# A gated attention layer and its 4-bit feed-forward in one program block: the last pair's chain is placed inside the feed-forward's first chunk

## The diff under test

Both blocks become one function with one block. The draining step 16 is reordered and step 17 goes: its last output products are placed at the end of step 16, and its squared norms, inverse norm, residual and statistics are placed inside units 0 to 3 of the first chunk. Step 16 makes the input tiles 0 to 4, the first chunk makes tiles 5 to 15. In the first chunk the gate and up products rotate through two PSUM banks, not four, since the other two hold the chain and the transposes. The second normalisation and the scaling of the down weights are on GpSimd, not VectorE; the scales of the down weights are loaded ahead of step 15's small transfers. Buffers of the feed-forward lie over those that only the attention uses.

```diff
+        xn2_more = sb("xn2_more", [P, 2, N])
+        xn2 = [xn2_more[:, 0, :], xn2_more[:, 1, :], ctx_raw[:, 0, :], ctx_raw[:, 1, :]]
...
+        d_scale = sb("d_scale", [P, IT, N], F16)
+
+
+        with ExitStack() as attention_only:
+            def at(name, shape, dt=F32):
+                return attention_only.enter_context(nc.sbuf_tensor(name, shape, dt))
...
+        wd_lo = sb("wd_lo", [P, IT, N], F32R)
+        sb("between", [P, 4 * N + 4 * O - IT * N // 2])
...
+        y_bank = drain_ring
+        gu_bank = [dve_pair[:, 0, :], dve_pair[:, 1, :], small[0][:, :], small[1][:, :]]
...
+        def xT_bank(k):
+
+            return drain_ring[k % 4] if k < 2 * TPC else small[1][:, :]
...
+            sp.dma_start(d_scale[:, :, :].rearrange("p g n -> p (g n)"),
+                         matrices[2][1].rearrange("g n -> (g n)").partition_broadcast(P)).then_inc(d_scale_in, 16)
             step(PAIRS - 1, 1, True, True, True, more=False)
...
+            def ffn_normalised(k):
+
+                if k >= 4:
+                    pool.wait_ge(xT_mm, k - 3)
+                pool.tensor_scalar(xn2[k % 4], xall[:, k, :], ln2_work[:, k, 0:1], ln2_work[:, k, 6:7],
+                                   ALU.subtract, ALU.mult).then_inc(xn2_ready, 1)
+
+            def scale_down(k):
+
+                w = width(k)
+                if k >= 2:
+                    pool.wait_ge(d_lo, k - 1)
+                pool.tensor_tensor(wd[0:w, k % 2, :], d_int[0:w, k, :], d_scale[0:w, k, :], ALU.mult).then_inc(d_scaled, 1)
...
+
             second_moments(0)
+            ffn_normalised(0)
+            ffn_normalised(1)
             step(PAIRS - 1, 1, True, False)
+            pool.wait_ge(ct_mm, PAIRS)
+            ffn_normalised(2)
+            ffn_normalised(3)
             second_moments(1)
+            ffn_normalised(4)
+            ffn_normalised(5)
+            ffn_normalised(6)
             step(PAIRS, 0, True, False)
-            second_moments(2)
-            step(PAIRS + 1, 1, True, False)
-            second_moments(3)
+            ffn_normalised(7)
+            pool.wait_ge(q_mm, 4 * PAIRS)
+            pool.wait_ge(w_int, PAIRS - 2)
+            pool.wait_ge(d_scale_in, 16)
+            scale_down(0)
+            scale_down(1)
+            for it in range(IT):
+                if it == 0:
+                    ffn_normalised(8)
+                    ffn_normalised(9)
+                    second_moments(2)
+                if it == 1:
+                    step(PAIRS + 1, 1, True, False)
+                if it:
+                    low_part(0, it - 1, True)
+                if 2 <= it <= 6:
+                    ffn_normalised(8 + it)
+                if it == 5:
+                    second_moments(3)
+                if it == 7:
+                    ffn_normalised(15)
+                if it + 2 < IT:
+                    scale_down(it + 2)
+            low_part(0, IT - 1, True)
...
-                    outputs()
-                    transposed(0, 2)
                     denominators()
-                    context()
                     act.wait_ge(scales_in, 32)
                     act.activation(s_rows, s_rows16, ACT.Copy, scale=1.0 / XSCALE).then_inc(s_cast, 1)
-                    transposed(2, 3)
+                    outputs()
+                    transposed(0)
+                    transposed(1)
+                    context()
+                    transposed(2)
+                    squared_norms()
                     act.wait_ge(sT_mm, 1)
                     sT = drain_ring[3]
                     act.activation(scale_T[:, 0:IT - 1, :].rearrange("p i s -> p (i s)"), sT[:, 0:(IT - 1) * 8],
                                    ACT.Copy).then_inc(sT_ready, 1)
                     act.activation(scale_T[0:width(IT - 1), IT - 1, :], sT[0:width(IT - 1), (IT - 1) * 8:IT * 8],
                                    ACT.Copy).then_inc(sT_ready, 1)
-                    transposed(3, 6)
-                    squared_norms()
-                    transposed(6, 12)
+                    transposed(3)
+                    transposed(4)
                     return
                 if drain:
+                    act.wait_ge(yn_ready, r - 1)
                     outputs()
-                    transposed(12, 14)
+                    transposed(5)
+                    transposed(6)
+                    transposed(7)
                     squared_norms()
-                    transposed(14, 16)
                     return
                 if not last:
...
+                    if first and it == 0:
+                        step(PAIRS + 1, PAIRS // 2, 1, False, False, True, drain=True)
+                    if first and it:
+                        high_down(it - 1)
+                    if before:
+                        high_part(*before)
+                    if first and 1 <= it <= TPC * 2:
+                        transposed(2 * TPC - 1 + it)
+                    if evacuate:
...
+            def last_output(t):
+
+                if t == 0:
+                    pe.wait_ge(m_evac, PAIRS)
+                    pe.wait_ge(ss_evac, PAIRS - 1)
+                pe.wait_ge(q_norm, 4 * (PAIRS - 1) + t + 1)
+                for b in range(2):
+                    last = pe.matmul(small[1][half(b), :], fold[:, b * OT + t, :], eq[:, (PAIRS - 1) % 2, t, b, :],
+                                     start=(t == 0), stop=(t == OT - 1))
+                if t == OT - 1:
+                    last.then_inc(f_mm, 1)
+
+            def last_squared_norms():
+                pe.wait_ge(y_evac, 2 * PAIRS)
+                for q in range(4):
+                    last = pe.matmul(small[1][32 * q:32 * q + 32, 0:P], batch_sum[:, :], ysq[:, q * P:(q + 1) * P],
+                                     start=True, stop=True)
+                last.then_inc(ss_mm, 1)
+
+            def last_inverse_norm():
+                pe.wait_ge(rn_gathered, 32 * PAIRS)
+                pe.wait_ge(yn_ready, PAIRS - 1)
+                pe.matmul(small[0][:, :], spread_batch[0:C, :], rn_rows[0:C, :], start=True, stop=True).then_inc(rn_mm, 1)
+
             def step(p, i, par, project, combine, residual, drain=False):
...
-                        ffn_input(9)
-                        spread_reciprocals(3)
-                        ffn_input(10, 11)
-                        spread_inverse_norm()
-                    else:
-                        ffn_input(12, 13)
-                        squared_norms()
-                        ffn_input(14)
-                        spread_inverse_norm()
-                        ffn_input(15)
+                    ffn_input(0)
+                    ffn_input(1)
+                    context(0)
+                    context(1)
+                    spread_reciprocals(0)
+                    context(2)
+                    context(3)
+                    spread_reciprocals(1)
+                    ffn_input(2)
+                    squared_norms()
+                    spread_reciprocals(2)
+                    scales_transposed()
+                    fold_context()
+                    ffn_input(3)
+                    spread_reciprocals(3)
+                    ffn_input(4)
+                    last_output(0)
+                    last_output(1)
+                    last_output(2)
+                    last_output(3)
+                    spread_inverse_norm()
...
+            def gate_up(j, it, job, first):
+
+                n, w, (g, m) = IT * j + it, width(it), divmod(job, 2)
+                if first and it == 0 and job == 0:
+                    pe.wait_ge(w_int, PAIRS - 2)
+                    pe.wait_ge(xT_lo_ready, TPC)
+                ring = 2 if first else 4
+                if job < ring:
+                    if not (first and it == 0):
+                        pe.wait_ge(acc_done, 6 * n + 1 - ring + job)
+                elif job < ring + 2:
+                    pe.wait_ge(s0_done, 2 * n + job - ring + 1)
+                else:
+                    pe.wait_ge(acc_done, 6 * n + job - ring - 1)
+                lhsT = w_gu[:, m, g, it * P:it * P + w]
+                rows = bass.ds(j * CHUNK, CHUNK)
+                pe.matmul(gu_bank[job % ring][0:w, :], lhsT, xT_hi[:, g, rows], start=True, stop=False)
+                pe.matmul(gu_bank[job % ring][0:w, :], lhsT, xT_lo[:, g, rows], start=False, stop=True).then_inc(gu_mm, 1)
...
+                    pe.wait_ge(in_hi_ready, n + 1)
+                    if first:
+                        pe.wait_ge(d_lo, it + 1)
+                        if it == 0:
+                            pe.wait_ge(xT_lo_ready, 2 * TPC)
...
+            def rest_of_attention(it, job):
+
+                if it == 0 and job in (1, 3, 5):
+                    ffn_input(5 + job // 2)
+                if it == 0 and job == 6:
+                    last_squared_norms()
+                if 1 <= it <= 2 * TPC and job == 3:
+                    ffn_input(2 * TPC - 1 + it)
+                if it == 3 and job == 1:
+                    last_inverse_norm()
+
```

(136 more changed lines are left out.)

434 lines of the change are left out of this document (139 added, 295 removed).

## The program it belongs to

```python
def xattn(q, k, v, Wq, Wk, Wv, Wo, bo, g):
    b = q.shape[0]
    qh = jnp.einsum('bcn,oc->bon', q, Wq).reshape(b, HEADS, DIM_HEAD, -1)
    kh = jnp.einsum('bcn,oc->bon', k, Wk).reshape(b, HEADS, DIM_HEAD, -1)
    vh = jnp.einsum('bcn,oc->bon', v, Wv).reshape(b, HEADS, DIM_HEAD, -1)
    qh = jax.nn.softmax(qh, axis=-2) * SCALE
    kh = jax.nn.softmax(kh, axis=-1)
    context = jnp.einsum('bhdn,bhen->bhde', kh, vh)
    out = jnp.einsum('bhde,bhdn->bhen', context, qh).reshape(b, HIDDEN, -1)
    out = jnp.einsum('bcn,oc->bon', out, Wo) + bo[None, :, None]
    norm = jnp.maximum(jnp.sqrt(jnp.sum(out * out, axis=1, keepdims=True)), 1e-12)
    return out / norm * g * np.sqrt(DIM)

def ffn(x2, Wg, Wu, Wd):          # the dequantised matrices: (q - (zero + 1)) * scale
    gate, up = x2 @ Wg, x2 @ Wu
    return ((gate * sigmoid(gate) * up) @ Wd).astype(float16)

x = x + tanh(g_xattn[0]) * xattn(layernorm(x), ctx, ctx, ...)
x = x + tanh(g_ffn[0]) * ffn(layernorm(x), ...)
```

## Where the time went without the edit

| | |
|---|---|
| median of the runs | 774.67 us (772.31 to 774.99) |
| the profiled execution: its time, its span | 776.33 us, 774.5 us |
| PE (TensorE matmul) busy | 710.8 us, 92% |
| DVE (VectorE) busy | 594.3 us, 77% |
| ACT (ScalarE) busy | 429.8 us, 55% |
| POOL (GpSimd) busy | 179.4 us, 23% |
| 420 to 430 us: PE busy, granted clock | 8.46 us, 1.00 |
| 450 to 460 us | 5.84 us, 0.50 |
| 470 to 480 us | 1.42 us, 0.59 |
| 480 to 490 us | 5.90 us, 0.56 |
| 490 to 500 us | 9.08 us, 1.00 |

### One profiled run, no edit

One profiled execution on the slowest core, in us unless ns is written; L12 is line 12 of the kernel. 1 busy time (PEld: TensorE's weight loads), 2 busy tenths in 40 slices (PEclk: granted clock), 3 DMA queues, 4 the chain that ended last, 5 costly groups with the idle time before them and its releaser, 6 DMA issues. The chain is left out here.

```text
span 774.5 us, 14824 instructions
## 1 busy us (share of the span) xinstructions
PE 710.8 (92%) x5063; PEld 378.8 (49%) x5063; DVE 594.3 (77%) x806; ACT 429.8 (55%) x764; POOL 179.4 (23%) x317
## 2 busy tenths in 40 slices
PE   4679999999999999999998762899999999999997
PEld 3435554555445544555455421355554555555555
DVE  6356888887888788788877462899988778877885
ACT  3656776777667766786666411444454444334333
POOL 5221222222222132213231022111111111222221
PEclk9699999999999999999999956899999999999999
DMA  3003302331233102220200000200001000000101
GB/s 104 28 6 85 85 14 85 87 85 34 59 87 83 53 25 73 71 67 10 73 19 5 7 2 1 74 1 1 1 1 41 15 0 19 35 0 0 41 14 54
DMA packets 29196, 29.90 MB, mean 39 GB/s; under 512 B 18628, under 2 KB 18756, under 8 KB 29036
## 3 DMA queue, kind: packets, MB, share of 16 engines
q1 hardware_dynamic: 26972, 28.85, 13.4%
q10 hardware_dynamic: 2192, 0.66, 0.3%
HBM read 23.49 MB, written 4.23 MB: 36 GB/s over the span
## 5 line engine op out<-in xcount | busy, mean ns | idle before, releaser
L1306 DVE SCALAR_TENSOR_TENSOR acc<-ffn_bank,scale_T,acc 128x512 f32<-128x512 f32 (+1 forms) x264 | 186.6, 748 | 39.0 <-PE ffn_bank L1259 34.1
L1258 PE MATMUL ffn_bank<-ek,w_gu 128*128 (+3 forms) x352 | 138.0, 392 | 2.3 <-PEq L90 1.8
L1259 PE MATMUL ffn_bank<-ekT,w_gu 128*128 (+3 forms) x352 | 134.4, 382 | 0.0
L990 DVE TENSOR_TENSOR eq<-eq,pair 128x1024 f32<-128x1024 f32 x64 | 78.1, 1221 | 53.7 <-PE pair L744 53.7
L1166 POOL TENSOR_TENSOR in_lo<-inter,in_hi 128x512 fp32r<-128x512 f32 (+1 forms) x44 | 56.4, 1282 | 229.3 <-ACT in_hi L1205 229.3
L1198 ACT ACTIVATE act_gate<-acc 128x512 f32<-128x512 f32 (+1 forms) x44 | 27.7, 631 | 144.3 <-DVE acc L1306 144.3
L484 ACT ACTIVATE ek<-pair,kneg 128x512 f32<-128x512 f32 x128 | 86.7, 686 | 8.5 <-DVE kneg L985 8.4
L1275 PE MATMUL ffn_bank<-wd_hi,in_hi 128*128 128x512 f32 (+1 forms) x176 | 86.7, 531 | 0.4 <-DVE wd_lo L1339 0.4
L1275 PE MATMUL ffn_bank<-wd_lo,in_hi 128*128 128x512 f32 (+1 forms) x176 | 86.7, 531 | 0.0
L982 DVE TENSOR_REDUCE qmax<-pair 128x16 f32<-128x1024 f32 x64 | 77.6, 1213 | 11.7 <-PE pair L625 11.5
L1258 PEld LDWEIGHTS ffn_bank<-ek,w_gu 128*128 128x128 bf16 (+1 forms) x352 | 34.9, 99 | 91.2 <-issue 48.8
(11 more groups left out here) (138 smaller groups left out, 1156.4 us busy)
## 6 DMA issues: line engine op xcount, KB each, us to landing
xall<-in_x SPq DMA_DIRECT2D x16, 256.0 KB, 2.7
ctx_raw<-in_ctx SPq DMA_DIRECT2D x16, 256.0 KB, 2.9
out_x<-xall SPq DMA_DIRECT2D x16, 256.0 KB, 2.0
zero<-zeros_plus SPq DMA_DIRECT2D x8, 344.0 KB, 5.4
packed<-in_L_ffn_gate_qweight SPq DMA_DIRECT2D x4, 688.0 KB
packed<-in_L_ffn_up_qweight SPq DMA_DIRECT2D x4, 688.0 KB
packed<-in_L_ffn_down_qweight SPq DMA_DIRECT2D x10, 256.0 KB
d_scale<-in_L_ffn_down_scales SPq DMA_DIRECT2D x1, 1408.0 KB, 6.0
```

The lines of the kernel that those rows point to most:

```text
L990: dve.tensor_tensor(e, e, dve_pair[:, :, :], ALU.mult).then_inc(q_norm, 1)
L1258: pe.matmul(gu_bank[job % 4][0:w, :], lhsT, xT_hi[:, g, rows], start=True, stop=False)
L1259: pe.matmul(gu_bank[job % 4][0:w, :], lhsT, xT_lo[:, g, rows], start=False, stop=True).then_inc(gu_mm, 1)
L1306: dve.scalar_tensor_tensor(out=acc[0:w, it % 3, m, :], in0=gu_bank[job % 4][0:w, :], scalar=scale_T[0:w, it, 4 * m + g:4 * m + g + 1], in1 ...
```

## On the chip

The kernel now needs 2.3% less time.

The changed kernel takes 756.0 us (755.8 to 756.2) against 774.53 us of the kernel before in the same comparison: 18.5 us less, a ratio of 0.9766 with a 95% interval of 0.9747 to 0.9785. The profiled executions differ by 20.5 us in their spans (774.5 and 754.0), since that of the kernel before ran 1.8 us above its median (776.33 us) and that of the changed one at 755.80 us.

What follows compares the result with a forecast made beforehand. It took TensorE to set the end from the feed-forward's first product on, after a drain no engine fills. It summed 774.7 - 34 + 13 = 753.7, so 753 us, with 743 to 763 to hold 8 times in 10.

Steps and rivals of the forecast that it cites:

- the return in the first chunk: First feed-forward chunk: added tiles, scalings and bank waits were forecast to give 13 us back.
- The drain, forecast to end near 451: End of attention: first gate product forecast near 451 us instead of 485.18, 34 us earlier.
- the 12.8 that were carried over: Draining step: 12.8 us from the denominators' evacuation to the first spread product, taken from the earlier trace, putting it near 438.
- where 13 were reckoned: From first spread product near 438 to first gate product near 451: four normalisations, a norms' transfer wait, last output products.
- The chunk, forecast at 79 us for 66, 13 more: First feed-forward chunk: about 79 us where it takes about 66 now, 13 us back.
- Should be waited for by nobody: First chunk: the last norm, residual and statistics go on beside full engines, with nobody waiting for them.
- In steady state that fits: First chunk, two banks: each product waits for the eviction two before; at 0.67 us, with down products between, that fits.
- Units of 7.2 to 7.6 us: First chunk: units of 7.2 to 7.6 us, about 79 us for the chunk.
- the eleven tiles were counted at 0.63 us of TensorE each: First chunk: eleven input tiles add 0.63 us of TensorE and 0.68 us of VectorE each, about 7 us on either.
- The way to slower, 785 us,: First chunk: two banks put 88 products in series at about 1.25 us each; chunk 110 us, 44 more, kernel 785 us.

## Review

### Why the prediction was right, and where it was not

The time before was 774.5 us, forecast were 753 us (743 to 763), measured 756.0. Direction, size and cause hold; the return in the first chunk was priced too low, and two statements about it were wrong. (The first chunk of the feed-forward has eleven units, each of 128 inner columns, the last of 96.)

*The cause.* The kernel is faster because the draining of the attention no longer stands alone ahead of the feed-forward: the first gate product comes at 450.0 us and not at 485.2. Two parts were undone alone. The larger is the last pair's chain (squared norms, transfer, power, transfer, residual), whose waits now pass beside gate and up products: with it put back ahead of the chunk the first product came at 461.4, 11.4 us later, and the kernel took 763.2 us, 7.2 more (an unknown share of it clock, as one of the four executions took 758.5 at a higher granted clock). With the denominators put back behind the output products the first product came 3.6 us later and the kernel took 761.0 us, 5.0 more, 1.2 of them because the clock fell in unit 2. So 15.0 of the 35.2 us are shown by experiments. The other 20.2 are read from the traces and not undone one by one. Some 7.3 lie between the last output products and the first gate product (19.7 us in the kernel before, 12.4 with only the chain put back), mainly the last tile, which was made there behind the last statistics. Some 12.9 lie ahead of that, where tiles 5 to 11 and second moments left the drain; 3.0 of these are the last output products at full and not at half clock.

*The drain, forecast to end near 451.* Right to a microsecond, though two of its terms erred against each other. The denominators' evacuation ended at 425.7 (forecast 425.5), but from there to the first spread product passed 9.4 us, not the 12.8 that were carried over. Of these 3.4 us, 1.3 lie ahead of VectorE's reciprocals: in the kernel before it did input tiles ahead of them (they began 5.5 us after the evacuation), and now they begin as soon as the transfer is in (4.3 us). The other 2.1 lie behind them (7.3 us, now 5.2), where TensorE had transposes and other products ahead of the spread product and now waits for its transfer. The rest took 14.9 us where 13 were reckoned: TensorE's order has 3.7 us of context products between the first and the second spread product, and VectorE waited 3.1 us for the second.

*The chunk, forecast at 79 us for 66, 13 more.* It was 83.3 for 68.8, 14.6 more. Both lengths were set too low, by 4.3 and 2.8 us, and their difference by 1.6. On the other side the drain gave 35.2 us for 34, so the sum of 21 us met the 20.5 us between the profiled spans by errors that nearly cancel, which is luck. The medians differ by only 18.5 us: the rows came from a run of the kernel before that lay 1.8 us above its median. That makes most of the 3 us between 753 and 756.0; 0.7 more is the rounding of 753.7 to 753.

*"Should be waited for by nobody": wrong.* The forecast said this of the last norm, residual and statistics. But in unit 2 VectorE waited 3.2 us for a low part that stood behind the last pair's inverse norm in GpSimd's order. With those two exchanged unit 2 took 7.34 us, not 9.65, and the kernel 753.4 us, 2.6 less than the changed one. The chain cost another 1.7 us in units 3 and 4 (8.33 and 7.82 us for a steady 7.22).

*"In steady state that fits": wrong.* The argument was that each product waits for the eviction two before it, and that an eviction of 0.67 us, with the down products between, is over by then. The 0.67 us is the mean of all of VectorE's operations; the evictions themselves took 0.75. And by the traces they do not come evenly: the product of gate and up, the low part of the weights and the tile's low part (0.68 us each) stand between them, and with two banks TensorE waits behind them. In the kernel before, two banks alone took a steady unit from 6.36 to 6.80 us, unit 10 from 6.24 to 7.59, and the kernel from 774.7 to 783.6. The changed kernel shows the same 6.80 in unit 9, which has no tile, and 7.60 in unit 10. That gives the banks 0.44 us for each of units 3 to 9 and 1.4 for unit 10, 4.4 of the 14.6 us, before what they cost in units 0 to 2. The Trainium skill says in "Perfetto Trace Analysis", under Optimizing Tensor Performance, that independent groups of matmuls should rotate through different PSUM banks so that one's evacuation overlaps the next's matmuls; two banks do rotate, and by these numbers rotation over two is not yet enough where the evacuating engine has other work between.

*Units of 7.2 to 7.6 us.* This was the forecast, and it is right for the steady ones (7.22 to 7.28), but for a wrong reason in part: the eleven tiles were counted at 0.63 us of TensorE each, and a tile costs 0.42 (7.22 with tiles, 6.80 without), because it falls partly into time that two banks leave idle. The banks, counted as nothing, make up for it.

*The account of the 14.6 us by unit.* These are differences to the kernel before, with the prices of the runs that changed one thing. Units 0 and 1: 3.4 (banks, tiles 5 to 8 and the chain together, not separated). Unit 2: 2.4, against 2.3 that went with the wait for GpSimd. Units 3 to 9: 3.1 for banks, 2.5 for six tiles, 1.7 for the chain (0.6 of it only beside a tile). Unit 10: 1.4 for banks. The sum is 14.5.

*The clock.* It was not in the sum, and that the sum held without it is partly luck. In the kernel before it stood at 0.50 from 450 to 460 us, the last output products took 6.64 us and the first gate products 0.63 us each; in the changed kernel they took 3.65 and 0.38. So TensorE began the chunk at 2.4 GHz and not at 1.2. With the chain put back, TensorE did nothing for 7.9 us ahead of the chunk, and the first product again ran at half clock (0.61 us). Nor is the clock safe inside the chunk: in two of the variants (denominators put back, and tiles 8 to 15 left out) it fell to half behind TensorE's wait in unit 2 (2.1 and 2.9 us long) and cost 1.2 us each time, while the changed kernel had the same wait of 2.1 us without a fall. The Trainium skill describes these two levels in "TensorE: Matmul & The Clock Gate", Part 1: half rate after idling, full rate after being kept busy. The trace of the kernel before agrees: 0.50 from 450 to 455 us, behind a stretch in which TensorE was busy 2.22 of 5 us, and 1.00 from 465 us, behind 6.6 us of output products without a pause.

*The way to slower, 785 us,* had product, release and eviction in series, 1.25 us for each of 88 products, so 10 us a unit. That didn't come about even where no down products lie between: units 0 and 1 took 6.91 and 7.27 us, with one bank filled while the other was emptied. The longest, 9.65 us, had the wait for GpSimd in it.

### What to carry to other kernels

A chain of small steps and transfers at the end of one stage is best put beside the dense work of the next, but then every engine's order decides: look for items of the dense work that stand behind a wait of the chain, above all on the engine that seemed to have time. A wait of some us that such an item gives TensorE can cost more than its length, as the clock may fall behind it (1.2 us in two of the runs). When the merge takes buffers from the dense loop, price them with the evicting engine's uneven order and not with its mean: here two PSUM banks for four cost 0.44 us in each steady unit and more at the start and the end (8.9 us in the whole kernel before, whose chunk began at half clock). Measure such a loan in the kernel before, by itself, before the merge.

### What the runs showed of the hardware

The normalisation of a tile of 128x512 fp32 with two scalars per partition takes GpSimd nearly four times as long as VectorE. The line of the kernel before and the one of the changed kernel, count and least, median and longest ns:

```profile
L1077 DVE TENSOR_SCALAR ctx_raw<-xall,ln_work x16: 531/542/546, 424.0 to 481.6; 128x512 f32<-128x512 f32 x16
```

```profile
L485 POOL TENSOR_SCALAR ctx_raw<-xall,ln_work x8: 2070/2080/2467, 417.7 to 512.6; 128x512 f32<-128x512 f32 x8
```

And while it runs, a VectorE operation that reads two SBUF tiles takes longer. The timeline of the changed kernel:

```profile
512.56 2.08 POOL L485 TENSOR_SCALAR ctx_raw<-xall,ln_work 128x512 f32<-128x512 f32 x1
...
512.72 1.15 DVE L1380 TENSOR_TENSOR inter<-act_gate,acc 128x512 f32<-128x512 f32 x1
```

Without the tiles, the same operation:

```profile
504.33 0.69 DVE L1375 TENSOR_TENSOR inter<-act_gate,acc 128x512 f32<-128x512 f32 x1 [0.57 <-POOL in_lo L500]
```

1.15 us and 0.69. In the changed kernel from 472 to 515 us, the five of these operations that began 0.15 us behind the start of such a normalisation took 1.15 or 1.16 us, and the one that began after it had ended took 0.68. VectorE's evictions from PSUM kept their 0.75 us (740 to 754 ns for 45 of them from 475 to 530 us). The Trainium skill names this sharing in "GPSIMD Engine Reference", section 1, Specifications: GpSimd's SBUF interfaces are shared with VectorE, with contention for instructions with two SBUF inputs. The trace agrees for this one operation. That the shared interfaces are the cause was not tested apart, and in the steady units it is part of what a tile costs.
